# Routing of the first half of the tokens: choice, places, lists and table one attention step earlier

**Profile.** One profiled execution on the slowest core, in us unless ns is written; L12 is line 12 of the kernel. 1 busy time (PEld: TensorE's weight loads), 2 busy tenths in 40 slices (PEclk: granted clock), 3 DMA queues, 4 the chain that ended last, 5 costly groups with the idle time before them and its releaser, 6 DMA issues.

```text
span 1063.7 us, 23990 instructions
## 1 busy us (share of the span) xinstructions
PE 897.4 (84%) x8635; PEld 716.3 (67%) x8635; DVE 666.0 (63%) x1737; ACT 436.0 (41%) x872; POOL 440.3 (41%) x722
## 2 busy tenths in 40 slices
PE   2867896999898889896899789987978888887898
PEld 2545684888686667675777568876856666665565
DVE  3898754786587655543566647555677777643565
ACT  0454534333234433231455255654414455554312
POOL 5554444353550545325675546355153543101100
PEclk9999856999999999997899679999999999999999
DMA  5412113221221400001233021222111010001352
GB/s 167 128 53 61 61 51 92 63 43 46 54 57 46 149 11 15 1 1 47 69 100 93 11 63 39 53 61 61 31 36 44 26 28 23 13 8 36 107 188 79
DMA packets 51889, 61.47 MB, mean 58 GB/s; under 512 B 7521, under 2 KB 36993, under 8 KB 51393
## 3 DMA queue, kind: packets, MB, share of 16 engines
q1 hardware_dynamic: 46352, 48.53, 15.2%
q0 software_dynamic: 4992, 10.23, 4.2%
q10 hardware_dynamic: 432, 1.18, 0.3%
HBM read 44.91 MB, written 9.24 MB: 51 GB/s over the span
## 4 chain that ended last, share of the span: by engine, by line
PE 58%; DVE 20%; issue 7%; ACT 5%; DMA 4%; POOL 3%; SPq 1%; another core or an unknown queue 1%; POOLq 0%; DVEq 0%; ACTq 0%
PE banks L424 8%; DVE NM L494 7%; PE banks L432 5%; PE bank L186 4%; PE banks L175 3%; PE banks L177 3%; PE banks L176 3%; PE banks L1850 3%; PE bank L2323 3%; PE bank L2214 3%; PE bank L445 3%; PE banks L1853 2%; ACT EE L468 2%; PE banks L1851 2%; PE banks L1852 2%
## 5 line engine op out<-in xcount | busy, mean ns | idle before, releaser
L424 PE MATMUL banks<-KT,QT 31*128 31x128 f32 (+1 forms) x1280 | 141.6, 350 | 63.4 <-DVE NM L494 29.7
L494 DVE TENSOR_REDUCE NM<-banks 128x4 f32<-128x1024 f32 (+1 forms) x112 | 136.9, 1222 | 87.6 <-PE banks L424 86.8
L468 ACT ACTIVATE EE<-banks 128x1024 f32<-128x1024 f32 x112 | 115.0, 1026 | 140.3 <-PE banks L432 140.1
L424 PEld LDWEIGHTS banks<-KT,QT 31*128 31x128 f32 x1280 | 101.4, 202 | 94.7 <-DVE NM L494 42.5
L432 PE MATMUL banks<-QT,KT 32*128 32x128 f32 x1792 | 143.4, 298 | 3.1 <-ACT EE L468 2.8
L1781 POOL DMA_INDIRECT XG<-xn,SL x92 | 89.6, 973 | 109.4 <-PE bank L1820 87.8
L432 PEld LDWEIGHTS banks<-QT,KT 32*128 32x128 f32 x1792 | 117.9, 198 | 6.4 <-ACT EE L468 2.8
L445 PE MATMUL bank<-EE,VV 128*32 128x128 f32 x1792 | 71.4, 291 | 0.3 <-issue 0.2
L1921 ACT ACTIVATE ONE<-CP,EC 128x128 fp32r<-128x128 f32 x92 | 37.1, 403 | 78.6 <-PE bank L2153 46.8
L2203 DVE TENSOR_TENSOR SUL<-bank,SUH 128x512 fp32r<-128x512 f32 x46 | 31.8, 691 | 44.2 <-ACT SUH L2198 42.7
L175 PE MATMUL banks<-HH,W1H 128*128 128x512 f32 x128 | 51.8, 405 | 8.2 <-DVE HH L2764 8.0
(11 more groups left out here) (434 smaller groups left out, 2438.9 us busy)
## 6 DMA issues: line engine op xcount, KB each, us to landing
RAW<-in_w SPq DMA_DIRECT2D x19, 512.0 KB
CBS<-cw SPq DMA_DIRECT2D x32, 256.0 KB, 3.5
ys<-Y SPq DMA_DIRECT2D x92, 64.0 KB
CTX<-in_ctx SPq DMA_DIRECT2D x7, 512.0 KB, 5.0
RAW<-in_w SPq DMA_DIRECT2D x8, 352.0 KB
KT<-in_keys SPq DMA_DIRECT2D x8, 256.0 KB, 3.0
KT<-KQ SPq DMA_DIRECT2D x32, 64.0 KB, 1.9
QT<-KQ SPq DMA_DIRECT2D x32, 64.0 KB, 1.9
```

The costliest lines, as they stand in the source:

```text
L424: ins = pe.matmul(out, self.QT[r, b1 % 4, 128 * g:128 * g + 128], moving(r, 128 * g), start=True, stop=True)
L468: act.activation(self.EE[:, b % 2, 2 * p:2 * p + 2, :].rearrange("p i k -> p (i k)"), self.K.SB[:, :], ACT.Exp).then_inc(sig("ee").sem, 1)
L494: dve.tensor_reduce(out, src, AX.X, ALU.max, negate=True).then_inc(sig("m1").sem, 1)
```

**Timings so far.**

| what | value |
| --- | --- |
| profiled execution, its span | 1064.98 us, 1063.7 us |
| busy PE, DVE, ACT, POOL | 897.4, 666.0, 436.0, 440.3 us |
| granted TensorE clock, 110 to 120, 120 to 130, 130 to 166 us | 1.00, 0.70, 0.50 |
| granted TensorE clock, 580 to 590, 590 to 600, 600 to 610 us | 1.00, 0.58, 0.50 |
| end of the first attention: table's copy on DVE (L1349) | starts 164.57, takes 0.14 us |
| end of the first attention: inverse root on POOL (L1406) | starts 164.16, takes 1.04 us |

**Reference program.**

```python
x = x + tanh(g_xattn[0]) * L0_xattn(ctx, layernorm(x), ...)      # 16 heads
xf = layernorm(x).reshape(-1, 128)
logits = xf @ Wg.T + bg
spk = (logits > 1.0)                       # layer 0 only; layer 2 takes the logits
topv, topi = top_k(spk, 2)
topw = softmax(topv)
comb = zeros((2048, 8)).at[rows, topi].add(topw)
out = sum over e of comb[:, e] * expert_e(xf)     # computed for chosen tokens only
```

**Change tried.** The second choice joins the first in the step k = 3, places and first columns go from k = 5 to 4, lists from 6 and 7 to 5 and 6, the table from 8 to 7. `dve_weights` goes from k = 4 to 5. The work itself is the same, and the experts' programs are the same.

```diff
 def pe(self, s, freed):
-        if self.half(s, 5):
+        if self.half(s, 4):
             freed = self.pe_rank(0, freed)
         for j in range(2):
-            if self.half(s, 6 + j):
+            if self.half(s, 5 + j):
                 freed = self.pe_list(0, j, freed)
-        if self.half(s, 8):
+        if self.half(s, 7):
             freed = self.pe_table(0, freed)
...
         if self.half(s, 3):
             self.dve_first(0)
+            self.dve_second(0)
         if self.half(s, 4):
-            self.dve_second(0)
-            self.dve_weights(0)
-        if self.half(s, 5):
             self.dve_places(0)
             self.dve_columns(0, 0, 0, 8)
-        if self.half(s, 6):
+        if self.half(s, 5):
+            self.dve_weights(0)
             self.dve_list(0, 0)
             self.dve_columns(0, 1, 0, 8)
+        if self.half(s, 6):
+            self.dve_list(0, 1)
         if self.half(s, 7):
-            self.dve_list(0, 1)
-        if self.half(s, 8):
             self.dve_table(0)
...
         for j in range(2):
-            if self.half(s, 5 + j):
+            if self.half(s, 4 + j):
                 self.pool_rows(0, j, 0, 8)
```

**Estimate beforehand.** In the changed steps PE waits for row maxima on DVE, behind the router's small operations. 1072.7 + 2.5 (first attention) + 3 (second) = 1078.2, rounded down to 1077.8 us, 8 in 10 between 1072.5 and 1082.5.

**Outcome.** Change in run time: +0.94%.

With the change the kernel takes 1082.78 us (median of 12 runs, 1079.94 to 1088.61), before 1073.82 us (12 runs, 1069.99 to 1083.66). The ratio is 1.0094, with a 95% interval from 1.0067 to 1.0121, so about 10 us are lost. Timed once more in another session the ratio was 1.0087 (1.0054 to 1.0121), about 9 us.

The account below looks back on a forecast made before the run.

Parts of the forecast that it names:

- The choice comes ahead of the maximum: Step 14 and the second attention's last maximum: the second choice makes the maximum 2.3 us later, all of it exposed.
- the places and columns behind the rank: First attention, step 15: the last batch's first maximum comes roughly 4.9 us later, with the first delay in it.
- 2.5 us remain at the end: First attention, step 16: PE gets 3.7 us back from the rank, pays 1.2 us for a list; end 2.5 us later.
- The second attention loses 3 us: Second attention: 2.3 us of exposed choice, about 0.5 us waiting for list rows on POOL, 0.7 us of table.
- The strongest way to not slower: Step 15: the rank runs before the clock falls, in half its time; maximum no later, small PE gains cancel the rest: 1072 us.
- The sum is rounded down: Whole kernel: the sum of 1078.2 us is lowered a little, to 1077.8 us, as some of it may hide.
- The earlier table gains nothing at the barrier: End of the second attention: the statistics of the last batches set the barrier, so the earlier table gains nothing.

**Why the change is slower, and where the prediction fell short.**

The main cause is the second choice. It is six dependent DVE operations, 2.27 us in all, and DVE now runs them ahead of row maxima that PE is already waiting for, once in each attention. PE's wait for the maximum grew from 2.7 to 4.9 us in the first attention and from 0.33 to 2.58 us in the second. The first attention shows the price at an equal clock. From the last maximum ahead of the change to the last statistics it took 44.73 us before and 47.54 with the change. With the choice put behind the maximum, and all else of the change kept, it took 45.33, and with the choice run twice 49.94. So of 2.81 us lost there the choice is 2.2, and a second copy costs another 2.4. In the second attention too a second copy made the wait 2.4 us longer. The two exposed choices thus make some 4.5 of the 9 to 10 us lost. Timed, the kernel with the choice run twice took another 0.40%, 4.3 us, but at a lower mean clock, so that this difference alone wouldn't show it.

They cost that where TensorE's clock is at 2.4 GHz: in one execution of the change in which it was at half speed ahead of the second attention's last maximum, PE came too late to wait for it at all. DVE does not take the maximum past the choice: in the second attention the scores were ready by 590.5 and their maximum ran at 594.13, after the choice. The Trainium skill ("PSUM — Partial Sum Buffer", section "Engine vs sequencer instructions") says that VectorE's queue is strictly first in, first out; the trace agrees, in these two times.

Step by step, each step of the prediction in short and what was measured:

- The choice comes ahead of the maximum and is exposed in full, 2.3 us in each attention: right where the clock was high, by 2.2 us of longer wait in each, and by the 2.4 us that its second copy cost.
- In the first attention the places and columns behind the rank then delay the next batch's maximum, 4.9 us with the first delay in it, and 2.5 us remain at the end: right in the trace. The distance from the last maximum ahead of the change to that one was 15.84 us before (117.62 to 133.46) and 20.80 us after (118.76 to 139.56), 4.96 us more; to the last statistics it was 2.81 us more. Timed with the change in this attention alone it was 4.7 us (0.9 to 8.6), and 2.3 us with the choice behind the maximum.
- The second attention loses 3 us, 2.3 for the choice, 0.5 for a wait for the list's rows and 0.7 for the table: this term was too small, and it is the step that failed. Its parts add up to 3.5 us, and not 3. With the change in the second attention alone the kernel took 1.0056 of the time before, 6.0 us (1.6 to 10.3). The choice's wait was as forecast, 2.25 us longer. The table's matmuls took 1.4 us on PE's path (617.70 to 619.15), twice their term. From the last maximum to the last statistics it took 27.55 us, where it took 26.03 us with the change in the first attention alone, in a run whose clock had fallen at about the same place (2.8 us after the start of that maximum, against 2.5): 1.5 us. That makes some 3.8 us in the traces. (From maximum to maximum the distance grew by 2.83 us, but 0.6 of it is a dip of the clock to half speed from 583 to 586 us, ahead of the choice; in the trace with the change in the second attention alone there was no such dip, and the distance was 2.26 us more.)
- The forecast also had nothing for the clock in this attention. In five executions that had the long wait there the clock fell to half from 1.2 us before to 2.5 us after the start of the last maximum; in three with the second attention unchanged it fell 2.8, 4.4 and 7.2 us after it (all read from windows of 1 us), and from the start of that maximum to the last statistics these three took 26.03, 25.23 and 23.84 us. So an earlier fall was worth up to 2.2 us, which with the 3.8 would come near the 6.0 that was timed. That the long wait brings the fall about isn't shown by these eight executions, and it stays open.
- The strongest way to not slower was that the rank runs before the clock falls, in half its time, and the next maximum then comes no later. The rank did so in two executions, one of the change and one with it in the first attention alone (1.91 and 1.89 us for its matmuls, against 3.10), but PE waited 4.3 us for the next maximum in both, and the first attention was still 1.6 to 1.7 us longer than before, from the last maximum ahead of the change to the last statistics. So this lessened the loss and didn't cancel it.
- The sum is rounded down, as some may hide: in the executions with the high clock nothing hid; in the one with the early half clock the second attention's 2.3 us did, but PE was slower there by itself.
- The earlier table gains nothing at the barrier: right. The last statistics still set the end: in the first attention they start at 166.30, and POOL's inverse root after them at 168.10, when the table had been copied by 162.0. What the table costs in its new step wasn't settled by timing: with the table alone put back the kernel took 1.0057 instead of 1.0087 to 1.0094, and with it put back beside the choice behind the maximum 1.0058 instead of 1.0041.

So the direction was right, and so was the mechanism of the choice and the maximum, but the sum was about half of what was lost: 1077.8 us forecast, at most 1082.5, and 1082.78 measured. (About 1 us of this gap is the kernel before, 1072.7 us in the forecast and 1073.82 in the 12 runs.) The traced parts, 2.8 us for the first attention and 3.8 us for the second, make 6.6 us; the remaining 3 us or so aren't located. A lower clock may be part of it: in a second session its mean was 0.927 over 6 runs of the change and 0.929 over 17 runs of the kernel before, which is an estimated 1.5 us, by the 5.4 us per 0.01 of a straight line through those 17 runs. No run here sets the clock by itself, so whether the change lowers it stays open.

**What to carry to other kernels.**

Moving small operations forward in an engine's program moves them ahead of something: look which result behind them another engine is idle for, and charge their whole length there, once for each such place. Work that is put behind the awaited result must still come ahead of its own user, or the wait only changes its name: with the choice put behind the maximum, PE in the second attention waited 1.99 us for the choice itself, ahead of the rank, where it had waited 2.25 us longer for the maximum. A step that ends early gains nothing where a barrier after it waits for something else.

**What was not expected of the hardware.**

The same program's end of the second attention took 23.84 us in the profiled run of the kernel before (584.32 to 608.16, last maximum to last statistics) and 26.03 us (598.76 to 624.79) where only the first attention had been changed. The two differ in where the clock fell. In that second run:

```profile
590.00:600.00 10.00, 8.94 (x123) 7.04 (x119) 5.79 (x16) 3.58 (x6) 2.71 (x3) 0.83 0.23 68
600.00:610.00 10.00, 9.11 (x66) 7.86 (x66) 6.81 (x28) 4.21 (x9) 4.76 (x7) 0.58 0.09 27
610.00:625.00 15.00, 12.26 (x85) 9.01 (x83) 8.45 (x35) 2.15 (x4) 8.12 (x16) 0.50 0.01 1
```

It was at half speed soon after the last maximum of 598.76, where before it was still at 0.97 over the 7 us from 585 on, which follow the start of that maximum at 584.32. PE had waited only 0.3 us for the maximum in either, so the long wait that the change brings isn't needed for an early fall. The Trainium skill ("TensorE: Matmul & The Clock Gate", section "What's actually happening") says that the clock is set by how busy the array was of late; the two runs of the same stretch show that this can turn out differently by 2.2 us with the same program.

Over the runs of the unchanged kernel the time follows the mean granted clock: 1064.5 us at 0.940 and 1079.9 us at 0.918. So a pair of single profiles can't price a change of under 1% here, and 11 or 12 runs still leave an interval of some 0.3 to 0.4% to either side. A wait of one line or a stretch at a known clock can be read where the total can't: PE's wait behind the choice in the first attention was 4.89 us in one and 4.95 us in four executions that had it there once, and the unchanged first attention took 44.73 us from its maximum to its statistics in two executions whose clock fell at nearly the same place.
